# One relu, sigmoid and product per step over four shared banks, and single transfers of 128 partitions

### What does this kernel compute?

```python
# x: (16, 64, 256, 256) float32
def _histc_argmax(x):
    flat = x.reshape(B * C, H * W)
    in_range = (flat >= 0.0) & (flat <= 255.0)
    idx = jnp.clip((flat * (256 / 255.0)).astype(jnp.int32), 0, 255)
    hist = jnp.zeros((B * C, 256), jnp.float32).at[rows, idx].add(in_range.astype(jnp.float32))
    return hist.argmax(axis=-1).reshape(B, C)

dominant = _histc_argmax(x)
att = (jnp.floor(x).astype(jnp.int32) != dominant[:, :, None, None]).astype(x.dtype)
a = jnp.einsum('bchw,oc->bohw', att, conv1_w) + conv1_b[None, :, None, None]
a = relu(_bn(a, bn1...))                     # 64 channels to 64
a = jnp.einsum('bchw,oc->bohw', a, conv2_w) + conv2_b[None, :, None, None]
a = sigmoid(_bn(a, bn2...))                  # 64 channels to 1
return x * a
```

### Which lines change?

`pre` and `logit` (two banks each) become one tensor `conv` of four banks, 128 x 2048. In a step conv1 fills all four, one relu over 2048 columns reads them, conv2 writes the same four, and one sigmoid reads them. `hidden` and `gate` become one buffer each of 2048 columns. One product multiplies the whole x tile; it comes in the next step, where the product of the second sub-step was. The sigmoid stands after `halves` in ScalarE's order. The next conv1 waits for the sigmoid of the step before. A load of x for the second pass is one transfer where it was two, and a store is one where it was four, issued after the whole product.

```diff
         att = [sb(f"att{i}", [P, COLS], bf16) for i in range(2)]
-        hidden = [sb(f"hidden{i}", [P, SUB], fp32) for i in range(2)]
-        gate = [sb(f"gate{i}", [P, SUB], fp32) for i in range(2)]
+        hidden = sb("hidden", [P, COLS], fp32)
+        gate = sb("gate", [P, COLS], fp32)
 
...
         diag = pb("diag", [P, 512], fp32)
-        pre = pb("pre", [P, SUB], fp32)
-        logit = pb("logit", [P, SUB], fp32)
+        conv_bank = pb("conv", [P, COLS], fp32)
 
...
 
-        xc = x.rearrange("r (h t) -> h r t", h=2)
-        outc = out.rearrange("r (h t) -> h r t", h=2)
-
-        def chunk(t, side, oc, lag, step, first, many):
+        def chunk(t, oc, lag, step):
             q = oc.o - lag // STEPS
...
                 q, s = q - 1, s + STEPS
-            return t[side][ds((q // QUADS) * C, C), ds((q % QUADS) * (STEPS * COLS) + (s * COLS + first), many)]
+            rows = t.rearrange("r (h t) -> h r t", h=2)
+            return rows[:, ds((q // QUADS) * C, C), ds((q % QUADS) * (STEPS * COLS) + s * COLS, COLS)]
 
...
         def _(sp):
-            def store(oc, j, lag, s):
-                e, b = oc.count(j, lag), buf2(j, lag)
-                sp.wait_ge(s_product, e * 2 + (s + 1))
-                for side in range(2):
-                    sp.dma_start(chunk(outc, side, oc, lag, j, SUB * s, SUB),
-                                 x2[b][C * side:C * (side + 1), SUB * s:SUB * (s + 1)]).then_inc(stored[b], 16)
+            def store(oc, j):
+                e, b = oc.count(j, L_OUT), buf2(j, L_OUT)
+                sp.wait_ge(s_product, e + 1)
+                sp.dma_start(chunk(out, oc, L_OUT, j), x2[b][:, :]).then_inc(stored[b], 16)
 
...
                         if oc.at_least(j, L_LOAD2, X2):
-                            sp.wait_ge(stored[b], (oc.o + ((j - L_LOAD2 - b) // STEPS)) * 64)
-                        for side in range(2):
-                            sp.dma_start(x2[b][C * side:C * (side + 1), :], chunk(xc, side, oc, L_LOAD2, j, 0, COLS))\
-                                .then_inc(x2_in[b], 16)
+                            sp.wait_ge(stored[b], (oc.o + ((j - L_LOAD2 - b) // STEPS)) * 16)
+                        sp.dma_start(x2[b][:, :], chunk(x, oc, L_LOAD2, j)).then_inc(x2_in[b], 16)
                     if oc.exists(j, L_LOAD1, n1):
...
                     if oc.exists(j, L_OUT, n1):
-                        store(oc, j, L_OUT, 1)
-                    if oc.exists(j, L_CONV, n1):
-                        store(oc, j, L_CONV, 0)
+                        store(oc, j)
 
...
             for b in range(X2):
-                sp.wait_ge(stored[b], 64 * n1 // X2)
+                sp.wait_ge(stored[b], 16 * n1 // X2)
 
...
                     hist, late, prep = oc.exists(j, L_HIST, n1), oc.exists(j, L_LATE, n1), oc.exists(j, L_PREP, n1)
-                    conv, last = oc.exists(j, L_CONV, n1), oc.exists(j, L_OUT, n1)
+                    conv = oc.exists(j, L_CONV, n1)
                     busy = prep or hist
 
-                    def sigmoid(s, lag):
-                        e = oc.count(j, lag)
-                        act.wait_ge(s_conv2, e * 2 + (s + 1))
-                        if oc.at_least(j, lag, 1):
-                            act.wait_ge(s_product, e * 2 + (s - 1))
-                        A.activation(gate[s][:, :], logit[:, :], ACT.Sigmoid,
-                                     bias=norm[:, 1:2]).then_inc(s_gate, 1)
-
-                    def relu(s):
+                    def sigmoid():
                         e = oc.count(j, L_CONV)
-                        act.wait_ge(s_conv1, e * 2 + (s + 1))
+                        act.wait_ge(s_conv2, e + 1)
                         if oc.at_least(j, L_CONV, 1):
-                            act.wait_ge(s_conv2, e * 2 + (s - 1))
-                        A.activation(hidden[s][:, :], pre[:, :], ACT.Relu,
-                                     bias=norm[:, 0:1]).then_inc(s_hidden, 1)
+                            act.wait_ge(s_product, e)
+                        A.activation(gate[:, :], conv_bank[:, :], ACT.Sigmoid, bias=norm[:, 1:2]).then_inc(s_gate, 1)
+
+                    def relu():
+                        act.wait_ge(s_conv1, oc.count(j, L_CONV) + 1)
+                        A.activation(hidden[:, :], conv_bank[:, :], ACT.Relu, bias=norm[:, 0:1]).then_inc(s_hidden, 1)
 
...
                         e, k = oc.count(j, L_HALVES), buf2(j, L_HALVES)
-                        act.wait_ge(x2_in[k], (oc.o + ((j - L_HALVES - k) // STEPS + 1)) * 32)
+                        act.wait_ge(x2_in[k], (oc.o + ((j - L_HALVES - k) // STEPS + 1)) * 16)
                         if not oc.at_least(j, L_HALVES, 1):
...
                         if oc.at_least(j, L_HALVES, 2):
-                            act.wait_ge(s_conv1, e * 2 - 2)
+                            act.wait_ge(s_conv1, e - 1)
                         A.activation(att[(j - L_HALVES) % 2][:, :].bitcast(i16), x2[k][:, :], ACT.Identity, scale=2.0,
...
                     if conv:
-                        relu(0)
-                    if last:
-                        sigmoid(1, L_OUT)
+                        relu()
                     if not busy and oc.exists(j, L_HALVES, n1):
...
                         evict(0, L_HIST)
-                    if conv:
-                        relu(1)
-                        sigmoid(0, L_CONV)
                     if busy and oc.exists(j, L_HALVES, n1):
                         halves()
+                    if conv:
+                        sigmoid()
                     if late:
...
                     hot, hist, late = oc.exists(j, L_ONEHOT, n1), oc.exists(j, L_HIST, n1), oc.exists(j, L_LATE, n1)
-                    prep, conv, last = oc.exists(j, L_PREP, n1), oc.exists(j, L_CONV, n1), oc.exists(j, L_OUT, n1)
+                    prep, last = oc.exists(j, L_PREP, n1), oc.exists(j, L_OUT, n1)
                     decide = oc.image is not None
...
 
-                    def product(s, lag):
-                        e, k = oc.count(j, lag), buf2(j, lag)
-                        dve.wait_ge(s_gate, e * 2 + (s + 1))
-                        cols = x2[k][:, SUB * s:SUB * (s + 1)]
-                        V.tensor_tensor(cols, cols, gate[s][:, :], ALU.mult).then_inc(s_product, 1)
+                    def product():
+                        e, k = oc.count(j, L_OUT), buf2(j, L_OUT)
+                        dve.wait_ge(s_gate, e + 1)
+                        V.tensor_tensor(x2[k][:, :], x2[k][:, :], gate[:, :], ALU.mult).then_inc(s_product, 1)
 
...
                     if last:
-                        product(1, L_OUT)
+                        product()
                     if hot:
...
                         attention()
-                    if conv:
-                        product(0, L_CONV)
                     if hot:
...
 
-                    def conv1(s):
+                    def conv1():
                         e, b = oc.count(j, L_CONV), (j - L_CONV) % 2
-                        if s == 0:
-                            pe.wait_ge(s_att, e + 1)
-                        if s == 1 or oc.at_least(j, L_CONV, 1):
-                            pe.wait_ge(s_hidden, e * 2 + s)
+                        pe.wait_ge(s_att, e + 1)
+                        if oc.at_least(j, L_CONV, 1):
+                            pe.wait_ge(s_gate, e)
                         pe.sem_inc(conv_begun, 1)
-                        for n in range(3):
-                            for side in range(2):
-                                rows = slice(C * side, C * (side + 1))
-                                for k in range(2):
-                                    last = T.matmul(pre[C * k:C * (k + 1), 512 * side:512 * (side + 1)],
-                                                    w_part[n][rows, :],
-                                                    att[b][rows, SUB * s + 512 * k:SUB * s + 512 * (k + 1)],
-                                                    start=n == 0, stop=n == 2)
+                        for s in range(2):
+                            for n in range(3):
+                                for side in range(2):
+                                    rows = slice(C * side, C * (side + 1))
+                                    at = SUB * s + 512 * side
+                                    for k in range(2):
+                                        last = T.matmul(conv_bank[C * k:C * (k + 1), at:at + 512], w_part[n][rows, :],
+                                                        att[b][rows, SUB * s + 512 * k:SUB * s + 512 * (k + 1)],
+                                                        start=n == 0, stop=n == 2)
                         last.then_inc(s_conv1, 1)
 
-                    def conv2(s, lag):
-                        e = oc.count(j, lag)
-                        pe.wait_ge(s_hidden, e * 2 + (s + 1))
-                        if s == 1 or oc.at_least(j, lag, 1):
-                            pe.wait_ge(s_gate, e * 2 + s)
+                    def conv2():
```

(21 more changed lines are left out.)

### Where does the old version spend its time?

The page is one execution under the profiler, slowest core; times in us unless marked ns, Lnnn a source line. Parts: engine busy times, 40 slices in busy tenths (PEclk is TensorE's granted clock), DMA queues, the critical chain, the costliest instruction groups (busy, mean ns, idle before and its releaser), DMA issues.

```text
span 3445.7 us, 186070 instructions
## 1 busy us (share of the span) xinstructions
PE 3090.7 (90%) x80896; PEld 2415.4 (70%) x80896; DVE 3288.2 (95%) x5051; ACT 3225.2 (94%) x2818; POOL 0.9 (0%) x5
## 2 busy tenths in 40 slices
PE   5889899999999999899999999999899999999975
PEld 5877777777777777777777777777677777777731
DVE  8989999999999999999999999999999999999943
ACT  6679999999999999999999999999999999999976
POOL 0000000000000000000000000000000000000000
PEclk9999999999999999999999999999999999999988
DMA  3268888888888888888888888888888888888888
GB/s 128 99 175 235 243 242 248 241 250 236 248 249 234 253 229 250 247 244 248 236 251 234 254 247 232 254 237 248 244 242 248 238 248 231 255 247 237 225 224 231
DMA packets 258951, 806.43 MB, mean 234 GB/s; under 512 B 29281, under 2 KB 29409, under 8 KB 226145
## 3 DMA queue, kind: packets, MB, share of 16 engines
q1 hardware_dynamic: 258048, 805.42, 81.4%
q10 hardware_dynamic: 864, 0.50, 0.0%
HBM read 537.37 MB, written 268.44 MB: 234 GB/s over the span
## 4 chain that ended last, share of the span: by engine, by line
DVE 69%; issue 19%; PE 8%; DMA 2%; ACT 1%; SPq 0%; DVEq 0%; ACTq 0%; POOLq 0%
DVE onehot_h L393 28%; DVE onehot_l L393 15%; DVE x L411 9%; PE counts L520 5%; DVE high L478 4%; DVE low L465 4%; DVE quanta L467 4%; DVE att L416 2%; DMA out_y<-x 2%; PE pre L561 2%; PE logit L576 1%; ACT gate L275 1%; DVE parts L495 0%; DVE best L425 0%; DVE sums L421 0%
## 5 line engine op out<-in xcount | busy, mean ns | idle before, releaser
L520 PEld LDWEIGHTS counts<-onehot_l,onehot_h 128*128 128x128 fp8e5 x65536 | 1960.8, 98 | 214.9 <-issue 207.9
L520 PE MATMUL counts<-onehot_l,onehot_h 128*128 128x64 fp8e5 x65536 | 2021.5, 194 | 45.9 <-DVE onehot_l L393 32.8
L393 DVE TENSOR_SCALAR onehot_h<-high 128x2048 uint16<-128x2048 uint16 x2048 | 1293.2, 683 | 10.0 <-PE counts L520 9.9
L411 DVE TENSOR_TENSOR x<-x,gate 128x1024 f32<-128x1024 f32 x512 | 622.8, 1216 | 91.3 <-ACT gate L275 91.3
L561 PE MATMUL pre<-att,w_part 64*64 64x512 bf16 x6144 | 452.4, 397 | 281.9 <-DVE att L416 228.9
L393 DVE TENSOR_SCALAR onehot_l<-low 128x2048 uint16<-128x2048 uint16 x1024 | 656.8, 683 | 0.0
L283 ACT ACTIVATE hidden<-pre,norm 128x1024 f32<-128x1024 f32 x512 | 586.7, 1146 | 59.3 <-PE pre L561 59.2
L275 ACT ACTIVATE gate<-logit,norm 128x1024 f32<-128x1024 f32 x512 | 587.5, 1148 | 17.1 <-PE logit L576 17.0
L576 PE MATMUL logit<-hidden,w 64*64 64x512 f32 x4096 | 562.1, 618 | 5.6 <-issue 3.8
L295 ACT ACTIVATE att<-x,edge 128x2048 int16<-128x2048 f32 x256 | 519.1, 2028 | 20.8 <-DMA x<-in_x 18.1
L341 ACT ACTIVATE low<-low 128x2048 uint16<-128x2048 bf16 x256 | 496.7, 1940 | 7.7 <-DVE low L465 7.7
(11 more groups left out here) (34 smaller groups left out, 300.3 us busy)
## 6 DMA issues: line engine op xcount, KB each, us to landing
x<-in_x SPq DMA_DIRECT2D x256, 1024.0 KB, 5.6
x<-in_x SPq DMA_DIRECT2D x512, 512.0 KB, 6.3
out_y<-x SPq DMA_DIRECT2D x1024, 256.0 KB, 4.1
keys<-in_keys ACTq DMA_DIRECT2D x1, 256.0 KB, 7.2
sel<-in_sel ACTq DMA_DIRECT2D x1, 128.0 KB, 7.1
w_rest<-in_w1t ACTq DMA_DIRECT2D x1, 32.0 KB, 2.4
w<-in_w ACTq DMA_DIRECT2D x1, 32.0 KB, 5.5
x<-in_gather ACTq DMA_DIRECT2D x1, 32.0 KB, 7.1
```

The costliest lines, as they stand in the source:

```text
L393: return V.tensor_scalar(dst, src.rearrange("p (t u) -> p t u", u=U), abs(by), mask, op, ALU.bitwise_and)
L411: V.tensor_tensor(cols, cols, gate[s][:, :], ALU.mult).then_inc(s_product, 1)
L520: last = T.matmul(counts[h][:, WN * g:WN * (g + 1)], oh[:, WM * at:WM * (at + 1)], ol[:, WN * at:WN * (at + 1)], start=t % PACK == 0, stop ...
```

### How long did it take before?

| | |
|---|---|
| median of 3 runs | 3441.65 us |
| profiled execution's own time | 3447.56 us |
| its span | 3445.7 us |
| VectorE (DVE) busy | 3288.2 us, 95% |
| ScalarE (ACT) busy | 3225.2 us, 94% |
| TensorE (PE) busy | 3090.7 us, 90% |
| weight loads (PEld) busy | 2415.4 us, 70% |
| mean granted TensorE clock | 0.978 |
| DMA | 806.43 MB, mean 234 GB/s, 258951 packets |

### What happened to the run time?

New time over old: 3.4542, so slower.

The changed kernel takes 11889.15 us (median of 4 runs, 11887.57 to 11890.72), the kernel before beside it 3441.02 us. The ratio is 3.4542, with a 95% interval of 3.4499 to 3.4585. The profiled span is 11887.0 us.

The account below looks back on a forecast made before the run. VectorE was taken to set the pace in the long middle stretch, and a serial ring of conv1, relu, conv2 and sigmoid in the last. The terms summed as 3441.65 - 15 - 15 + 19 + 3 = about 3434 us, range 3408 to 3466.

Parts of the forecast that it names:

- The step that failed: Second-pass loads and stores: single transfers of 128 partitions move the same bytes and were worth nothing by themselves.
- the middle stretch: Long part where VectorE sets the pace: one product of 2048 columns saves 15 us, its shorter gate wait another 15 us.
- the last stretch: Some 17 second-pass steps after the last histogram step: 1.1 us longer each, some 19 us, plus about 3 us at the end.
- The strongest reason for a longer time: Serial last steps at the lower clock throughout, about 11.3 us each, and middle waits that only move: near 3475 us.
- The chance of 0.27 for a slower kernel: Whole kernel: 0.27 for slower, beside 0.48 for faster and 0.25 for within 0.2%.
- the product's wait for the gate: Before the last steps, about 26 us: should mostly go, as the one gate is ready before the step begins; given 15 us.
- this ring: Last steps: with shared banks conv1, relu, conv2 and sigmoid run serially, 9.6 to 9.8 us a step, some 19 us more.
- 19 + 3 us: Last steps: 19 us for their serial order, 3 us at the end for a last product and store twice as long.
- the row times that the forecast cited: Last steps: conv1's half 1.49 us and conv2's half 1.92 us at the lower clock, relu about 2.0 and sigmoid 2.0 us.
- The forecast sum of -8 us: Whole kernel: 3441.65 - 15 - 15 + 19 + 3 = about 3434 us.

### Why was the prediction wrong?

The forecast was 3434 us, in a range of 3408 to 3466; the kernel took 11889.15 us.

- **The step that failed** said that single transfers of 128 partitions "move the same bytes and are worth nothing by themselves". The bytes are the same; the number of DMA engines that carry them is not. The main cause of the slowdown is that each second-pass load and store is written as a pattern of 2 x 64 rows, and such a transfer ran on 2 of the 16 engines. These transfers put alone into the kernel before took 11925.68 us. The changed kernel with each of them cut in two transfers of 64 partitions, at the same addresses, took 3444.15 us, 0.9989 of the kernel before (0.998 to 0.9999). And with the single transfers kept, but their rows written as one dimension of 128, it took 3438.6 us. Two readings give the number of engines. Where the second pass runs alone, the DMA share is 0.12 of 16 engines, or 2/16, at 50 GB/s, and everything waits for transfers. And the small packets are 2 for each of these transfers in the changed kernel, 16 for each in the two repaired kernels, 4 with an outer dimension of 4.
- The Trainium skill, page "DMA: Bandwidth & Descriptors", section "Why a DMA increments its semaphore by 16 and not by 1", states that a transfer takes the largest number of engines up to 16 that divides the slowest dimension, not of size 1, of both its patterns. By that rule 2 x 64 rows go on 2 engines, 4 x 32 on 4 and 128 on 16, and the small packets of all these runs agree.
- **The cost follows from the number of engines and the page before.** There 16 engines moved 244 GB/s at a share of 0.85, or 17.9 GB/s for a busy engine. Two engines with 1.114 MB each a step would need 62 us at that rate, almost five times the 12.9 us that a step of the middle stretch took. They took 46.1 us, at 24.2 GB/s each: an engine moved more when only two carried the large transfers, and why stays open. Over the roughly 235 steps of the middle stretch 33.2 us more are 7800 us, and the last stretch took 824 us instead of 160. Together that is about 8460 us, against 8448 us measured.
- **The strongest reason for a longer time was sought in the wrong place.** It was given as a ring of waits in the last stretch, all at the low clock, with 3475 us. No case was given for the transfers, though the diff changed every one of the second pass. The chance of 0.27 for a slower kernel came true in its sign only.
- **The middle stretch** was forecast about right. 15 us were expected from one product of 2048 columns in place of two of 1024, and 15 us from the product's wait for the gate. The kernel with the transfers cut by halves shows both: its last histogram began 27.2 us earlier than before. Up to there VectorE was busy for 16.1 us less (3210.08 against 3226.23). Its waits for the gate fell from 26.1 us to nothing, while its waits for the histogram matmuls, for which the forecast had no term, rose from 9.9 to 20.9 us. With some 4 us of smaller idle times its idle time fell by 11.1 us in all.
- **The last stretch** came out near its forecast as well, in part by luck. One shared set of banks makes conv1, relu, conv2 and sigmoid follow each other, and this ring was to make a step 9.6 to 9.8 us long and cost 19 + 3 us. In the same run a step took 9.66 us and the stretch 23.8 us more than before, with the granted clock at 0.71 in a window where it had been 0.80. But the row times that the forecast cited, doubled, make 2 x 1.49 + 2.0 + 2 x 1.92 + 2.0 = 10.8 us; its estimate lay between that and about 8 us for the full clock, with no reason given for the place. It fit because in that step conv1 took 1.80 us and conv2 3.58 us: one near its short time, the other near its long one.
- **Net of the arithmetic:** gain and loss nearly cancel. The forecast sum of -8 us came out as -3.4 us in the spans of one execution each (3442.3 against 3445.7) and -2.5 us in the medians (3444.15 against 3446.69). Single executions of the kernel before lie up to 9 us apart, so the parts of this sum are less sure than their digits. In the changed kernel itself neither can be seen, as ScalarE waits 33 us of each step for its tile.

### What carries over to other kernels?

When a diff rewrites transfers, compare the patterns and not only the bytes: read what the outermost dimension becomes on each side, since one transfer of 2 x 64 rows ran on 2 engines where two of 64 rows, or one of 128, ran on 16. In a profile the sign is a low DMA share with everything waiting for transfers. In a stretch where only such transfers run, the share came near the number of engines (0.12 for 2/16, 0.22 for 4/16), and the small packets for each transfer gave the number itself. And the chain names the transfer that lands last, not always the one that is ill-shaped. With the stores spread over 16 engines and only the load on 2, it still put 54% down to the stores and 20% to the loads, though cutting that load in two as well brought 7613.58 us down to 3444.15 us.

### What did the runs show of the hardware that was not expected?

- A load or a store of this shape costs about the same alone: 7613.58 us with the load, 7672.23 us with the store. Over 3446.69 us of the kernel before these are 4166.9 and 4225.5 us, together 8392.4, against 8448 us with both. So the two add up, as they would if both used the same two engines, and with both under way the DMA share of 0.12 left no room for more than two.
- The rate of a DMA engine is no constant. It moved 24.2 GB/s when two carried loads and stores, 22.3 GB/s on those two when only one kind was confined, and 18.3 GB/s with four. With all 16, the same 8 KB pieces at 245 to 246 GB/s left the engines busy for 0.82 of the time as pairs of 64 rows and 0.68 as 128 neighbouring rows. The number of engines and the addresses changed together in some of these runs, so what sets the rate stays open.
- Issuing a store could take long. One took 9.08 us to issue in the changed kernel, where one in the kernel with 128 rows in one dimension took 0.35 us. The number of engines that carry the store does not explain it. With the single store and the load cut in two it took 0.65 us, and with transfers over 4 engines 0.63 us, but with the single load two stores spread over 16 engines took 10.88 us together. So it was long where a load of 2 x 64 rows was issued ahead of it; why stays open.

The rows, from the kernel with the single load, the one with the single store and the one with 128 rows in one dimension:

```profile
2016.81 10.88 SPq L215 DMA_DIRECT2D out_y<-x  x2
...
2026.55 0.65 SPq L214 DMA_DIRECT2D out_y<-x  x1
...
2029.78 0.35 SPq L214 DMA_DIRECT2D out_y<-x  x1
```
